# One fused transformer kernel: values stored ahead of keys, the integer weight rounded ahead of the first fold, adapter rows gathered, and GpSimd scaling the probabilities of tiles 3 to 7

## The chip, the cores and the metric

The kernel runs on one core of one Trainium2 chip. The metric is the device time of one execution in microseconds (us); it is 129.36 us before the change (median of 3 runs, 129.12 to 129.6).

## What is computed

The input `x` holds 4 sequences of 256 tokens with 256 features. Two residual steps follow each other. The first is attention with a paged key and value cache behind an integer product, the second a projection with a low-rank adapter for each sequence behind a small mixture layer. Cut to what matters:

```python
q, k, v = x@Wq.T, x@Wk.T, x@Wv.T            # 8 query heads, 4 key heads of 32
q, k = rope(rms(q), pos), rope(rms(k), pos)
k_blocks = k_blocks.at[blk, :, off, :].set(k)   # new rows go into the cache,
v_blocks = v_blocks.at[blk, :, off, :].set(v)   # a later token may overwrite a row
k_all, v_all = k_blocks[block_tables], v_blocks[block_tables]
p = softmax(where(allowed, q @ k_all.T * SCALE, -inf))   # window of 128 positions
y = (p @ v_all) @ Wo.T
yq, wq = round(y / y_scale), round(weight / w_scale)   # by row, max |.| / 127
x = x + (yq @ wq.T) * y_scale * w_scale + bias
h = x @ W.T + ((x @ A[adapter].T) @ Bm[adapter].T) * scaling[adapter]
x = x + relu(h @ W_up.T) @ W_down.T + sum(softmax(top2(h @ W_gate.T))) * (h @ W_expert)
```

## The kernel before, in words

The 1024 tokens are eight tiles of 128; tile m belongs to sequence b = m // 2. Every engine has its own list of steps, written out by hand in its block, and semaphores join them: an engine works its list strictly in order, so a step that waits holds back all that stands behind it.

**Opening.** SP and ScalarE (ACT) load the tables, the turned `x` and the weights. TensorE (PE) forms keys and values of a sequence in one bank of `ps_scores` (`keys_values`, L1116), then broadcast rows for the search of the cache (L1135 to L1140), then the queries. ACT squares and copies them. VectorE (DVE) works out which row of the cache each position reads (`m_ge`, `cand`, `m_le`, `win`, `idx`, L847 to L908) and normalises and rotates the keys into `kv_new` (L892 to L897). SP writes `kv_new`, keys and values side by side, in two halves to the DRAM tensor `kv_rows` (L309). GpSimd (POOL) has fetched the older rows of the cache by two indirect loads (L349); ACT reorders them (`old_part`, L548), and SP writes them behind the new rows' place (L303). Only when all of `kv_rows` is written does POOL gather the 12 key and value tiles by indirect loads (`gather`, L394).

**Adapters.** All eight adapters are loaded (`lora_sb`), and `sel` holds for each sequence the scaling on the rows of its own adapter and zero on the others (L836). ACT scales the 128 adapter rows by it (`a_sel`, L561). PE multiplies `Bm` and `W` into `W_up`, `W_expert` and `W_gate` once (`projected_weight`, `projected_adapters`), and then, for each sequence, `adapter(b)` multiplies `a_sel` into the product; ACT copies that to `w_comp` (`adapter_part`, L603), and POOL adds the common part (`adapted_weight`, L390).

**A tile.** `scores(m)` on PE; ACT copies one half of each score row to `folded` and DVE folds the other half in by a mask (`fold`, L609 and L958); DVE takes the maximum (L965); ACT takes the exponentials with their sum (`exps`, L619, eight heads of 128 columns); DVE scales by the inverse sum (`normalise`, L972); PE turns the result (`turn_probs`), ACT copies it (L627), POOL clears a triangle (`older`, L429), and PE multiplies by the values (`attend`). Then come `output`, `quantise` (L979 to L985), `turn_rounded`, `int_product`, `residual` (L996, L1000), `turn_x1`, `up`, `expert`, `gate`, `gated`, `shared` and `finished` (L1025). The integer weight is rounded by DVE in `int_weight` (L932 to L940), which stands behind `maximum(1)`. POOL also adds the bias to `x` (`bias`, L374).

The helper `mm` is L1111 and `turn` is L1114, so nearly all of PE's rows carry one of these two lines; they are told apart by their tiles.

Of the kernel before, what the change touches and what calls it, by code (L numbers as in the profile page):

```python
# [27 lines left out]
P = 128  # L28
# [11 lines left out]
RB = 32  # L40
# [32 lines left out]
C_ADAPT = C_ROWS_H + 1  # L73
C_INTS = C_ADAPT + 1
C_NORM = C_INTS + 2 * B
POOL_ADDS = (0, 1, 2, 3)
# [4 lines left out]
W_1, W_B, W_UP, W_EXP, W_GATE = 0, D, D + P, 2 * D + P, 3 * D + P  # L81
# [6 lines left out]
I_LEN, NINT = NBLK, NBLK + 1  # L88
L_A, L_S, NLORA = 0, D, D + 1


def build(nc, x, x_turned, k_blocks, v_blocks, w_qkv_in, w_rest_in, w_int, lora, tables, bias_in, consts, out):
    with ExitStack() as ctx:
# [3 lines left out]
        def sem(name):  # L97
            return ctx.enter_context(nc.semaphore(name))
# [22 lines left out]
        lora_sb = sb("lora_sb", [P, NLORA])  # L121
# [7 lines left out]
        a_sel = sb("a_sel", [P, B, D])  # L129
# [106 lines left out]
        old_in, old_out, new_out = sem("old_in"), sem("old_out"), sem("new_out")  # L236
# [12 lines left out]
        dve_sel, act_sel, pe_eff, act_eff, pool_eff = sem("dve_sel"), sem("act_sel"), sem("pe_eff"), sem("act_eff"), sem("pool_eff")  # L249
# [5 lines left out]
        act_exp, dve_probs, pe_pT = sem("act_exp"), sem("dve_probs"), sem("pe_pT")  # L255
        act_pT, pool_pT, pool_vd = sem("act_pT"), sem("pool_pT"), sem("pool_vd")
# [26 lines left out]
        def _(sp):  # L283
# [8 lines left out]
            sp.dma_start(lora_sb[:, :], lora).then_inc(lora_in, 16)  # L292
# [3 lines left out]
            sp.dma_start(bias_bc[:, :], dram_view(bias_in, [[0, P], [1, D]])).then_inc(row_in, 16)  # L296

            sp.dma_start(w_rest[:, :, W_O:], rest[:, :, W_O:]).then_inc(wrest_in[1], 16)
            sp.wait_ge(old_in, 32)
            sp.dma_start(x_tok[:, :, :], x.rearrange("b (u p) d -> p (b u) d", p=P)).then_inc(x_in, 16)  # L300

            sp.wait_ge(act_old, 2)
            sp.dma_start(kv_rows[NEW:, :].rearrange("(s o) c -> s o c", o=BLOCK), old_rows).then_inc(old_out, 16)  # L303
            sp.wait_ge(act_kv, 2 * B)
            rows = kv_rows[0:NEW, :].rearrange("(p n) c -> p n c", n=NT)
# [17 lines left out]
        def _(pool):  # L323
# [24 lines left out]
            for dst, cache in ((old_k, k_blocks), (old_v, v_blocks)):  # L348
                pool.indirect_dma_start(out=dst, out_offset=None, in_=cache.rearrange("n g o d -> n (g o d)"),  # L349
                                        in_offset=bass.IndirectOffsetOnAxis(ap=idx_h[0:B * HB, 0:1], axis=0)  # L350
                                        ).then_inc(old_in, 16)
# [19 lines left out]
            def bias(half):  # L371

                tiles = slice(half * (NT // 2), (half + 1) * (NT // 2))
# [1223 lines left out]
```

## Time and profile before

| | |
|---|---|
| time, median of 3 runs | 129.36 us |
| time of the profiled execution | 129.06 us |
| its span | 127.3 us |
| around the span (129.06 - 127.3) | 1.76 us |
| busy: PE, DVE, ACT, POOL | 106.6, 102.4, 85.5, 64.3 us |
| PE's clock granted over the span | 0.96 |

The span is what the views below cut up; what lies around it is added to get the time. Busy time is a mean over stages with different limits: in some stretches PE is never idle, in others it waits for DVE or for a load. The profile also names, for each idle stretch of an engine, what ended it (its releaser), and follows the work that ended last back through these releasers: that is the chain.

### The profile page before, as it was taken

The page shows a single profiled execution, that of the slowest core. Times are in us where ns is not written, and L with a number is a line of the kernel's source. Part 1 is how long each engine was busy: PE and PEld are TensorE (multiplying, and loading weights), DVE is VectorE, ACT ScalarE, POOL GpSimd, SP SyncE. Part 2 cuts the span into 40 slices and gives each one's busy share as a digit, 9 for nine tenths or more (in the row PEclk, how much of TensorE's full clock was granted, in tenths as well). Part 3 has the DMA queues.
Part 4 walks back from the last instruction along what each step waited for, and adds up shares of the span by engine and source line. Part 5 has one row for each costly group of instructions (what it writes and reads, how often), then busy time and mean ns, then how long its engine had stood idle before and what let it go on. Part 6 is the DMA issues. An engine that isn't in the chain of part 4 may idle for free.

```text
span 127.3 us, 2323 instructions
## 1 busy us (share of the span) xinstructions
PE 106.6 (84%) x735; PEld 74.7 (59%) x735; DVE 102.4 (80%) x230; ACT 85.5 (67%) x271; POOL 64.3 (50%) x69
## 2 busy tenths in 40 slices
PE   6989999992969943159895985999998999999990
PEld 2378988461435431057554464776677687688880
DVE  0896699999967999995979999898969878647652
ACT  2747619996155999808998994979897594434330
POOL 8795970000577899805891799930620360550000
PEclk9999999999689999855999999999999999999999
DMA  3999997554042301000210000000000200200022
GB/s 98 299 364 253 184 295 255 136 199 184 1 117 88 115 9 31 10 5 0 68 58 0 0 5 0 3 0 5 0 0 3 88 0 0 82 0 8 0 82 82
DMA packets 6412, 9.95 MB, mean 78 GB/s; under 512 B 752, under 2 KB 5140, under 8 KB 6292
## 3 DMA queue, kind: packets, MB, share of 16 engines
q1 hardware_dynamic: 5008, 6.99, 17.6%
q0 software_dynamic: 704, 2.16, 6.4%
q10 hardware_dynamic: 688, 0.66, 1.6%
q8 instruction: 6, 0.10, 0.3%
q14 instruction: 6, 0.05, 0.1%
HBM read 7.12 MB, written 2.69 MB: 77 GB/s over the span
## 4 chain that ended last, share of the span: by engine, by line
PE 44%; DVE 29%; DMA 12%; ACT 8%; issue 3%; POOL 1%; SPq 1%; DVEq 0%; POOLq 0%
PE ps_spare L1111 15%; PE ps_turn L1111 12%; PE ps_scores L1111 9%; PE ps_turn L1114 7%; DMA kv_rows<-kv_new 5%; DVE probs L972 5%; DMA xT<-in_x_turned 4%; ACT probs L619 4%; DVE w_i L938 3%; DMA kv<-kv_rows,idx 2%; DVE folded L958 2%; DVE neg_max L965 2%; DVE xT L1000 1%; ACT folded L609 1%; PE ps_spare L1114 1%
## 5 line engine op out<-in xcount | busy, mean ns | idle before, releaser
L619 ACT ACTIVATE probs<-folded,neg_max 128x128 f32<-128x128 f32 x64 | 24.8, 394 | 0.0
L429 POOL TENSOR_SCALAR_AFFINE_SELECT turned<-turned 128x1024 f32<-128x1024 f32 x8 | 8.7, 1094 | 27.7 <-ACT turned L627 27.7
L394 POOL DMA_INDIRECT kv<-kv_rows,idx x12 | 12.1, 1007 | 17.6 <-DMA kv_rows<-kv_new 14.7
L1114 PE MATMUL ps_turn<-cst,probs 128*128 128x128 f32 x64 | 9.6, 299 | 4.6 <-DVE probs L972 4.6
L627 ACT COPY turned<-ps_turn 128x1024 f32<-128x1024 f32 x8 | 8.1, 1012 | 7.6 <-PE ps_turn L1114 7.4
L958 DVE COPY_PREDICATED folded<-cst,ps_scores 128x512 f32<-128x512 uint32 x16 | 11.0, 727 | 2.6 <-ACT folded L609 2.5
L972 DVE TENSOR_TENSOR probs<-probs,rden 128x1024 f32<-128x1024 f32 x8 | 12.5, 1557 | 0.3
L619 ACT ACTIVATION_READ_ACCUMULATOR probs<-folded,neg_max 128x1 f32 x64 | 12.3, 193 | 0.0
L1114 PEld LDWEIGHTS ps_turn<-cst,probs 128*128 128x128 f32 x64 | 7.9, 155 | 7.3 <-issue 6.1
L1111 PE MATMUL ps_scores<-w_qkv,xT 128*128 128x256 f32 x48 | 11.0, 382 | 0.4 <-DMA xT<-in_x_turned 0.4
L1111 PEld LDWEIGHTS ps_scores<-w_qkv,xT 128*128 128x128 f32 x48 | 9.0, 190 | 2.0 <-issue 0.9
L965 DVE TENSOR_REDUCE neg_max<-folded 128x8 f32<-128x1024 f32 x8 | 9.7, 1209 | 0.1
L609 ACT COPY folded<-ps_scores 128x512 f32<-128x512 f32 x16 | 8.9, 586 | 1.2 <-PE ps_scores L1111 1.1
L390 POOL TENSOR_TENSOR w_comp<-w_comp,w_proj 128x1024 f32<-128x1024 f32 x4 | 9.6, 2403 | 0.0
L1111 PE MATMUL ps_scores<-kT,qT 32*128 32x256 f32 x128 | 9.2, 406 | 0.0
L1111 PEld LDWEIGHTS ps_spare<-k_raw,w_comp 128*128 128x128 f32 x56 | 7.2, 191 | 0.7 <-issue 0.4
L1111 PE MATMUL ps_spare<-k_raw,w_comp 128*128 128x128 f32 x56 | 7.5, 277 | 0.0
L1111 PEld LDWEIGHTS ps_scores<-kT,qT 32*128 32x128 f32 x128 | 6.8, 201 | 0.6
L1111 PE MATMUL ps_spare<-ones 128*128 128x512 bf16 x15 | 5.5, 548 | 1.0 <-POOL ones L332 1.0
L1111 PE MATMUL ps_spare<-w_comp,k_raw 128*128 128x264 f32 x20 | 5.4, 392 | 0.2 <-ACT yT L641 0.2
L1111 PE MATMUL ps_spare<-w_rest,kv_new 128*128 128x256 f32 x16 | 4.2, 386 | 1.4 <-DVE xT L1000 1.4
L1111 PE MATMUL ps_scores<-b_proj,a_sel 128*128 128x512 f32 x8 | 5.2, 786 | 0.0
(237 smaller groups left out, 272.4 us busy)
## 6 DMA issues: line engine op xcount, KB each, us to landing
xT<-in_x_turned SPq DMA_DIRECT2D x4, 256.0 KB, 5.6
x_tok<-in_x SPq DMA_DIRECT2D x1, 1024.0 KB, 5.5
kv_rows<-kv_new SPq DMA_DIRECT2D x2, 512.0 KB, 6.3
w_rest<-in_w_rest SPq DMA_DIRECT2D x1, 904.0 KB, 11.9
out_x<-xT SPq DMA_DIRECT2D x3, 256.0 KB, 2.1
kv_rows<-turned SPq DMA_DIRECT2D x1, 576.0 KB
w_qkv<-in_w_qkv ACTq DMA_DIRECT2D x2, 256.0 KB, 4.2
w_rest<-in_w_rest SPq DMA_DIRECT2D x1, 512.0 KB, 12.0
```

What stands on the lines that cost most here:

```text
L390: pool.tensor_tensor(w_comp[:, b, :, 0:X_GATE], w_comp[:, b, :, 0:X_GATE], w_proj[:, :, 0:X_GATE], ALU.add).then_inc(pool_eff, 1)
L394: pool.indirect_dma_start(out=kv[:, b, c, :], out_offset=None, in_=kv_rows[:, :], in_offset=bass.IndirectOffsetOnAxis(ap=idx[:, c, b:b + 1 ...
L429: pool.affine_select(pT_old[:, m % 2, :, :], pT_all[:, m % 2, :, :], pattern=[[0, H], [-1, P]], compare_op=ALU.is_gt, fill=0.0, base=0, ch ...
L609: nc.scalar.copy(folded[:, n % 2, 4 * k:4 * k + 4, :], ps_scores[:, 2 * k:2 * k + 2, :].rearrange("p g (i k) -> p (g i) k", i=GS)[:, :, P: ...
L619: nc.scalar.activation(probs[:, n % 2, h, :], folded[:, n % 2, h, :], ACT.Exp, bias=neg_max[:, n % 2, h:h + 1], accum_out=den[:, n % 2, h: ...
L627: nc.scalar.copy(pT_all[:, m % 2, :, :].rearrange("p h t -> p (h t)"), ps_turn[:, :, :].rearrange("p k t -> p (k t)")).then_inc(act_pT, 1)
L938: last = dve.tensor_scalar(w_i[:, c, :], w_i[:, c, :], w_inv[:, c:c + 1], MAGIC, ALU.mult, ALU.add)
L958: dve.copy_predicated(folded[:, n % 2, 4 * k:4 * k + 4, :], cst[:, C_OLD:C_OLD + P].bitcast(U32).unsqueeze(1).to_broadcast([P, H // 2, P]) ...
L965: dve.tensor_reduce(neg_max[:, n % 2, :], folded[:, n % 2, :, :], AX.X, ALU.max, negate=True).then_inc(dve_max, 1)
L972: dve.tensor_tensor(probs[:, q, :, :], probs[:, q, :, :], rden[:, q, :].unsqueeze(2).to_broadcast([P, H, P]), ALU.mult).then_inc(dve_probs, 1)
L1111: return nc.tensor.matmul(out_, lhsT, rhs, start=start, stop=stop)
L1114: return nc.tensor.transpose(out_, in_, ident)
```

## The change

It has seven parts.

1. The values' half of `kv_new` is written to `kv_rows` as soon as ACT has copied it, and only the keys' halves wait for DVE. The older rows are written from ACT's queue, ACT reorders them ahead of the keys' square root, and each of the two parts waits for its own load. The loads of `bias_bc`, of the last part of `w_rest` and of `x_tok` move behind the arrival of the first sequence's last gather.
2. PE forms the search rows behind two sequences of keys and values instead of three. DVE's product of the two masks moves ahead of the keys' variance.
3. The adapter rows of the four sequences (16 rows for each, in 32 partitions) are gathered by one indirect load with index `ab_i`. `Bm` is turned by PE (two transposes, copied by ACT to `b_turned`). `a_sel` with its four scalings goes; the scaling and a zero for the 16 unused partitions are in `live`. `adapters(d)` multiplies the four sequences at once, each on its own 32 partitions, and replaces the four `adapter(b)`.
4. DVE rounds the integer weight ahead of the first fold, without the clamp.
5. For tiles 3 to 7 DVE only takes the inverse sum, and POOL scales the probabilities.
6. The orders of all four lists from there on are rewritten, with `adapted_gates` now behind `scores(4)`.
7. POOL's `value_step(1)` and `value_step(2)`, `bias`, `adapted_weight` and `rotate_scale_q(3)` stand at other places between the `older` steps.

```diff
+            sp.wait_ge(act_kv, 2 * B)
+            sp.dma_start(rows[:, :, P:], kv_new[:, :, P:]).then_inc(new_out, 16)
             for k in range(2):
                 sp.wait_ge(dve_k, k + 1)
                 tiles = slice(NT // 2 * k, NT // 2 * (k + 1))
-                sp.dma_start(rows[:, tiles, :], kv_new[:, tiles, :]).then_inc(new_out, 16)
+                sp.dma_start(rows[:, tiles, 0:P], kv_new[:, tiles, 0:P]).then_inc(new_out, 16)
+
+            sp.wait_ge(kv_end[0], 16)
+            sp.dma_start(w_rest[:, :, W_O:], rest[:, :, W_O:]).then_inc(wrest_in[1], 16)
+            sp.dma_start(bias_bc[:, :], dram_view(bias_in, [[0, P], [1, D]])).then_inc(row_in, 16)
+            sp.dma_start(x_tok[:, :, :], x.rearrange("b (u p) d -> p (b u) d", p=P)).then_inc(x_in, 16)
...
+            pool.wait_ge(dve_adapt, 1)
+            pool.indirect_dma_start(out=ab_sel[:, :], out_offset=None, in_=lora,
+                                    in_offset=bass.IndirectOffsetOnAxis(ap=ab_i[:, 0:1], axis=0)).then_inc(lora_in, 16)
...
+            def normalise(m):
+
+                q = m % 2
+                pool.wait_ge(dve_rden, POOL_NORM.index(m) + 1)
+                pool.tensor_tensor(probs[:, q, :, :], probs[:, q, :, :],
+                                   rden[:, q, :].unsqueeze(2).to_broadcast([P, H, P]), ALU.mult).then_inc(pool_probs, 1)
...
+            old_part(0, old_k)
+            old_part(1, old_v)
+            act.wait_ge(act_old, 2)
+            act.dma_start(kv_rows[NEW:, :].rearrange("(s o) c -> s o c", o=BLOCK), old_rows).then_inc(old_out, 16)
             act.wait_ge(dve_var, 1)
             nc.scalar.activation(std[:, 0:NT * G], var[:, 0:NT * G], ACT.Sqrt).then_inc(act_std, 1)
-            act.wait_ge(old_in, 32)
-            old_part(0, old_k)
-            old_part(1, old_v)
+            act.wait_ge(pe_bT, 1)
+            nc.scalar.copy(b_turned[:, :, :].rearrange("p c k -> p (c k)"), ps_turn[:, 0, 0:D]).then_inc(act_bT, 1)
...
             def normalise(m):
                 q = m % 2
                 dve.wait_ge(act_exp, H * (m + 1))
-                link(dve.reciprocal(rden[:, q, :], den[:, q, :]))
+                inverse_sum = dve.reciprocal(rden[:, q, :], den[:, q, :])
+                if m in POOL_NORM:
+                    inverse_sum.then_inc(dve_rden, 1)
+                    return
+                link(inverse_sum)
...
             variance_rest()
+            int_weight()
             outside_sequence(0)
             query_step(1)
             fold(0, 0)
             fold(0, 1)
+            maximum(0)
             outside_sequence(1)
-            maximum(0)
             fold(1, 0)
             fold(1, 1)
             maximum(1)
-            int_weight()
+            outside_sequence(2)
             normalise(0)
...
-            def adapter(b, pair):
-
-                pe.wait_ge(act_sel, b + 1)
+            def adapters(d, pairs):
+
                 pe.wait_ge(act_ww, 2)
-                for d in range(DC):
-                    last = mm(pair[:, d, :], a_sel[:, b, d * P:(d + 1) * P], b_proj[:, :], stop=(b in POOL_ADDS))
...
+                for b in range(B):
+                    rows = slice(b * RB, (b + 1) * RB)
+                    last = mm(pairs[b // 2][:, b % 2, :], ab_sel[rows, L_A + d * P:L_A + (d + 1) * P], b_proj[rows, :])
                 last.then_inc(pe_eff, 1)
```

PE's list from the search rows to the first matmul of the projected weight, first before and then with the change (`abe` and `v_diag` make the search rows, `w_qkv,xT` to `ps_scores` keys and values while in banks 0 to 3, then with `ps_spare` the queries):

```order
L1111 MATMUL ps_scores<-w_qkv,xT 128x256 [waits xT_in2]
L1111 MATMUL ps_scores<-w_qkv,xT 128x256 x3
L1111 MATMUL ps_turn<-cst,abe 128x128 [waits dve_rows,masks_in]
L1111 MATMUL ps_turn<-cst,abe 128x128 x2
L1111 MATMUL ps_turn<-v_diag,in_row 128x4 x3
L1111 MATMUL ps_scores<-w_qkv,xT 128x256 [waits xT_in3]
L1111 MATMUL ps_scores<-w_qkv,xT 128x256 x3
L1111 MATMUL ps_spare<-w_qkv,xT 128x256 [waits wq_in]
```

```order
L1135 MATMUL ps_turn<-cst,abe 128x128 [waits dve_rows,masks_in]
L1135 MATMUL ps_turn<-cst,abe 128x128 x2
L1135 MATMUL ps_turn<-v_diag,in_row 128x4 x3
L1135 MATMUL ps_scores<-w_qkv,xT 128x256 [waits xT_in2]
L1135 MATMUL ps_scores<-w_qkv,xT 128x256 x3
L1135 MATMUL ps_scores<-w_qkv,xT 128x256 [waits xT_in3]
L1135 MATMUL ps_scores<-w_qkv,xT 128x256 x3
L1138 MATMUL ps_turn<-cst,ab_sel 128x128 [waits dve_rid,lora_in]
L1138 MATMUL ps_turn<-cst,ab_sel 128x128
L1135 MATMUL ps_spare<-w_qkv,xT 128x256 [waits wq_in]
```

The search rows now stand ahead of the third sequence's keys and values, and all of the queries stand behind two transposes that wait for the gathered adapter rows.

ACT's list from the last adapter product to the second tile's exponentials, before and with the change (`w_comp` is `adapter_part`, `folded` is `fold`, `kT` and `qT` are keys and queries):

```order
L535 COPY kT<-ps_spare 128x128 [waits pe_kT]
L603 COPY w_comp<-ps_turn 128x2x512 [waits pe_eff]
L609 COPY folded<-ps_scores 128x512 [waits pe_scores] x2
L682 ACT_TABLE_LOAD
L682 ACTIVATE exp_ahead<-cst 128x1
L603 COPY w_comp<-ps_spare 128x2x512 [waits pe_eff]
L527 COPY kT<-ps_turn 128x384 [waits pe_kT]
L609 COPY folded<-ps_scores 128x512 [waits pe_scores] x2
L520 COPY qT<-ps_spare 128x512 [waits pe_qT]
```

```order
L560 COPY kT<-ps_turn 128x128 [waits pe_kT]
L628 COPY w_comp<-ps_scores 128x2x512 [waits pe_eff] x2
L628 COPY w_comp<-ps_turn 128x2x512 [waits pe_eff]
L628 COPY w_comp<-ps_spare 128x2x512 [waits pe_eff]
L634 COPY folded<-ps_scores 128x512 [waits pe_scores] x2
L706 ACT_TABLE_LOAD
L706 ACTIVATE exp_ahead<-cst 128x1
L552 COPY kT<-ps_spare 128x384 [waits pe_kT]
L545 COPY qT<-ps_turn 128x512 [waits pe_qT]
L643 ACTIVATE probs,den<-folded,neg_max 128x128 [waits dve_max]
```

All four copies of `w_comp` now stand between the last keys' copy and the first fold, where one stood.

POOL's list from tile 3 on, with the change (`probs` is `normalise`, `turned` is `older`, `w_comp` is `adapted_weight`); before, there was no row of `probs` on POOL:

```order
L441 TENSOR_TENSOR probs<-probs,rden 128x1024
L449 AFFINE_SELECT turned<-turned 128x1024
L434 TENSOR_TENSOR v_diff<-kv 128x256
L449 AFFINE_SELECT turned<-turned 128x1024
L441 TENSOR_TENSOR probs<-probs,rden 128x1024
L403 TENSOR_TENSOR w_comp<-w_comp,w_proj 128x2x512
L449 AFFINE_SELECT turned<-turned 128x1024
L441 TENSOR_TENSOR probs<-probs,rden 128x1024
```

Each scaling now shares one list with the `older` and `adapted_weight` steps around it.

## Rows read from the trace of the kernel before

**Rows 1.** The page, its span
```profile
span 127.3 us, 2323 instructions
```

**Rows 2.** Windows: stretch, length, busy PE, PEld, DVE, ACT, POOL (instructions), clock, DMA share, GB/s
```profile
37.50:55.40 17.90, 10.10 (x86) 5.65 (x86) 16.63 (x24) 14.11 (x46) 14.53 (x14) 0.94 0.17 51
65.40:78.30 12.90, 9.60 (x90) 5.64 (x86) 12.63 (x18) 11.83 (x38) 9.32 (x8) 1.00 0.01 1
78.30:124.20 45.90, 45.12 (x349) 34.73 (x349) 35.20 (x100) 28.91 (x108) 15.31 (x10) 1.00 0.06 19
124.20:127.30 3.10, 0.00 (x0) 0.00 (x0) 0.85 (x2) 0.00 (x0) 0.00 (x0) 1.00 0.24 85
```

**Rows 3.** The chain that ended last: start, length, what
```profile
25.26 6.99 DMA kv_rows<-kv_new
...
33.03 1.27 POOL kv L394
...
37.53 0.41 PE ps_spare L1114 x2
...
49.10 3.92 DVE w_i L938 x2
...
53.04 0.83 DVE w_i L940
...
55.39 1.94 PE ps_turn L1114 x8
...
62.44 2.89 ACT probs L619 x15
```

**Rows 4.** The waits of DVE: who waited for whom, us in total, times, longest
```profile
DVE abe_bc L841 <- PE ps_turn L1111: 2.0, 1, 2.0
...
DVE rstd L862 <- ACT std L570: 1.1, 1, 1.1
```

**Rows 5.** DMA issues: tensor, queue, count, KB each, median us to landing
```profile
kv_rows<-kv_new SPq DMA_DIRECT2D x2, 512.0 KB, 6.3
out_x<-xT SPq DMA_DIRECT2D x3, 256.0 KB, 2.1
...
probs<-in_v_blocks,idx_h POOLq DMA_INDIRECT x1, 10.2
```

**Rows 6.** Timeline of the opening: start, length, engine, line, operation, tiles
```profile
6.36 0.91 POOL L349 DMA_INDIRECT probs<-in_v_blocks,idx_h  x1 [0.30 <-issue]
15.32 3.62 PE L1111 MATMUL ps_spare<-w_qkv,xT 128*128 128x256 f32 x16
21.21 1.89 ACT L548 COPY turned<-probs 36x2048 f32<-36x2048 f32 x1
25.16 0.57 DVE L899 TENSOR_TENSOR m_ge<-m_ge,m_le 128x816 bf16<-128x816 bf16 x1
25.66 3.12 PE L1111 MATMUL ps_scores<-w_rest 128*128 128x512 f32 x16
```

**Rows 7.** Timeline around the first folds
```profile
39.93 1.03 PE L1111 MATMUL ps_scores<-kT,qT 32*128 32x256 f32 x16
39.97 1.02 ACT L603 COPY w_comp<-ps_turn 128x1024 f32<-128x1024 f32 x1
40.89 1.98 PE L1111 MATMUL ps_spare<-b_proj,a_sel 128*128 128x512 f32 x4
41.04 1.07 ACT L609 COPY folded<-ps_scores 128x512 f32<-128x512 f32 x2
42.13 1.28 ACT L682 ACT_TABLE_LOAD   x1
```

**Rows 8.** Timeline of POOL and DVE together
```profile
54.02 1.23 DVE L972 TENSOR_TENSOR probs<-probs,rden 128x1024 f32<-128x1024 f32 x1
...
64.90 2.36 POOL L374 TENSOR_TENSOR x_tok<-x_tok,bias_bc 128x1024 f32<-128x1024 f32 x1
...
65.60 2.75 DVE L972 TENSOR_TENSOR probs<-probs,rden 128x1024 f32<-128x1024 f32 x1
```

More of the change, by code:

```diff
@@ L452, in _ @@
             bias(0)
+            adapted_weight(0)
+            bias(1)
+            value_step(1)
+            normalise(3)
             older(2)
[L454 removed]
+            value_step(2)
+            older(3)
+            normalise(4)
             adapted_weight(1)
[L456 to L457 removed]
             older(4)
[L459 removed]
+            normalise(5)
+            adapted_weight(2)
+            normalise(6)
             older(5)
             older(6)
[L462 removed]
+            value_step(3)
+            normalise(7)
             older(7)
@@ L717, in _ @@
             fold(5, 1)
-            turned_probs(3)
-            turned_x1(1, bB)
-            exps(4, H // 2, H)
-            turned_rounded(2, bB)
-            gate(0)
-            keys(3, bA)
-            queries(3, bT1)
+            turned_probs(2)
+            exps(4, 0, H // 2)
+            keys(3, bT0)
+            gate(0)
+            turned_x1(1, bT1)
+            up(0, bA)
+            exps(4, H // 2, H)
+            turned_probs(3)
+            attended(2, bB)
+            fold(6, 0)
@@ L1064, in _ @@
             normalise(4)
-            residual(2, bT0)
-            fold(6, 0)
-            finished(0, bT1)
-            fold(6, 1)
-            normalise(5)
-            gated(1, bB)
-            maximum(6)
-            quantise(3, bA)
+            finished(0, bA)
+            quantise(2, bT0)
+            fold(6, 0)
+            fold(6, 1)
+            quantise(3, bA)
+            normalise(5)
+            maximum(6)
+            residual(2, bT0)
+            gate_in(1, bT1)
+            gated(1, bT1)
@@ L1089, in _ @@
+            quantise(4, bA)
+            gated(2, bB)
+            fold(7, 1)
+            maximum(7)
+            quantise(5, bT1)
+            finished(2, bB)
+            gate_in(3, bT0)
+            normalise(7)
+            residual(4, bA)
+            gated(3, bT0)
+            finished(3, bT1)
+            quantise(6, bB)
             residual(5, bA)
-            quantise(6, bB)
             gate_in(4, bT1)
+            residual(6, bA)
+            quantise(7, bT0)
             gated(4, bT1)
-            quantise(7, bT0)
@@ L1140, in _ @@
             last.then_inc(pe_rows, 1)
+            keys_values(2)
             keys_values(3)
+            pe.wait_ge(lora_in, 16)
+            pe.wait_ge(dve_rid, 1)
+            for c in range(DC):
+                last = turn(ps_turn[:, 0, c * P:(c + 1) * P], ab_sel[:, L_B + c * P:L_B + (c + 1) * P])
+            last.then_inc(pe_bT, 1)
             pe.wait_ge(wq_in, 16)
@@ new lines, in _ @@
+            queries(3, bB)
+            adapted_gates()
+            pe.wait_ge(act_yT, 1)
+            output(1, bT1)
+            pe.wait_ge(act_qT, 4)
+            int_product(0, bB)
+            scores(5)
+            pe.wait_ge(act_oT, 2)
+            turn_rounded(1, bT0)
+            pe.wait_ge(dve_x1, 1)
+            turn_x1(0, bB)
+            pe.wait_ge(act_yT, 2)
+            pe.wait_ge(dve_yround, 2)
+            turn_probs(2)
+            pe.wait_ge(act_x1T, 1)
+            expert(0, bB)
@@ new lines, in _ @@
+            pe.wait_ge(act_pT, 3)
+            int_product(1, bT1)
+            keys(3, bT0)
+            pe.wait_ge(act_gates, 1)
+            up(0, bA)
+            pe.wait_ge(dve_x1, 2)
+            turn_x1(1, bT1)
+            scores(6)
+            pe.wait_ge(act_kT, 5)
+            pe.wait_ge(act_x1T, 2)
+            turn_probs(3)
+            pe.wait_ge(dve_moe, 1)
+            attend(2, bB)
+            pe.wait_ge(act_u, 1)
+            shared(0, bA)
+            pe.wait_ge(act_pT, 4)
+            output(2, bT0)
```

529 lines of the change are left out of this document (232 added, 297 removed).

## The prediction

> **What bounds the kernel now.** I read the windows first [rows 2], then the chain of waits [rows 3], then single stretches. The windows show two regimes. From 78.3 us to 124.2 us PE is busy for 45.12 of 45.9 us: nothing but less PE work, or an earlier start, shortens that. From 65.4 to 78.3 it is busy for 9.60 of 12.9 us, and from 37.5 to 55.4 for only 10.10 of 17.9 us, while DVE has 16.63 and ACT 14.11. The last 3.1 us hold no PE work at all. The chain names what sits ahead of PE: the key store, issued at 25.26 us and landing 6.99 us later, POOL's first gather at 33.03, the first keys on PE at 37.53, and then DVE's rounding of the integer weight from 49.10 to 53.87, with PE's first turned probabilities behind it at 55.39 [rows 3]. So the question is how far the opening and that stall shrink, and whether PE's 54.7 us of work after 65.4 us (9.60 + 45.12, with 4.1 us idle between) still run without more holes.
>
> **The opening, DVE and the store.** DVE waits 2.0 us for the search rows [rows 4]; they stand behind 24 matmuls of keys and values, and now behind 16. Sixteen of them take 3.62 us [rows 6], so the eight that step back free 1.8 us. I take 1.5, since DVE's own part is ready only a little earlier. DVE then reads the search rows at about 12.2 us instead of 13.7. The mask product moves in front and gives 0.57 us back [rows 6]. Keys are ready 0.9 us earlier, their second store issued at 24.4. That store carried 1 MB in two halves beside 576 KB of old rows. Now 512 KB remain. Bounds: 2.1 us, as for a 256 KB store on quiet queues, and 6.99 as now [rows 3, 5]. I take 3.3, near the lower end, because the values leave at about 16.7 us and the old rows at about 21 (two reorderings of 1.89 us each [rows 6] behind ACT's last copy at 16.7). The latter fits just ahead of the square root, which DVE asks for at 22. So the stores land at 27.7 and POOL gathers from 28.5, not 33.03: 4.5 us earlier, and the first keys could be turned at 33.0, not 37.53.
>
> **The opening, PE.** They won't be. PE now needs the gathered adapter rows ahead of the queries. That load is third on POOL's queue; the second was issued at 6.36 and took 10.2 us [rows 5, 6]. The third is issued at 7.6 and, with the same 10 us, lands at 17.5; PE arrives at 15.7 (12.1 + 3.6 for the two sequences). Bounds: nothing, if it lands by 15.7, and 4 us more if the queue drains one load after another. Behind it stand the transposes (0.5), 7.2 us of queries (twice 3.62), 3.6 of the projected weight and 3.1 of the projected adapters [rows 6], so 31.9; ACT's three copies take until 33.3, and the first joint adapter product 1.0. This price is taken from the scores, whose sixteen 32-row passes of 256 columns take 1.03 us [rows 7]; by bounds it is 1.0, if the four sequences run beside each other, and 3.9 if they don't (four matmuls at 1.98 us for two). So first keys at 34.3: 3.2 us are won, not 4.5. Queries and last keys follow to 36.3.
>
> Then the rewritten list of ACT gives most of it back: two copies of `w_comp` of 1.02 us each stand ahead of the first scores and two more ahead of the first fold [rows 7], three more than before there. First fold at 40.4, against 41.04: **0.6 us won** so far. What is not lost: the third and fourth copy no longer come later.
>
> **The stall behind the first folds.** The rounding leaves its place. The two rows of 3.92 and 0.83 us with 0.9 us of small steps ahead of them [rows 3] come to 5.8 us between `maximum(1)` and `normalise(0)`. Its new place, ahead of `outside_sequence(0)`, is where DVE waits 1.1 us for a square root [rows 4]; there I charge 2 us of which nearly all is hidden (cover gone: it costs up to 4, as the rows took beside POOL's long additions). Next in line is ACT. From the first fold on I add its list: folds of 1.07, the table with its first use 1.5, keys and queries 2.2, three tiles of exponentials at 3.2 (the chain's 2.89 us from 62.44 and the first instruction ahead of them [rows 3]), two turned copies at 1.0, the weight 0.95, one attended 0.4. With three more folds that is 40.4 + 1.1 + 1.5 + 18.3 = 61.3. I find no wait longer than 0.2 in it, since probabilities 0 are ready at 50.9 instead of 55.25. So the third tile's exponentials end at **61.5 us, where the chain has 65.33** [rows 3]: 3.8 us won.
>
> **From there to the end.** PE's remaining work was 54.7 us. `adapter(3)` leaves (1.9, by [rows 7]), `adapted_gates` comes in (1.0): 53.8. DVE loses five scalings of 1.23 us [rows 8]; POOL takes them at the price of its bias addition of the same size, 2.36 us [rows 8]. So each turn of probabilities is 1.1 us longer but waits in no queue of DVE. What is late next is DVE's residual: the scaling that began at 65.60 did so 0.7 us behind POOL's addition and lasted 2.75 us instead of 1.23: it ended 1.1 us after POOL did [rows 8]. So a DVE operation with two operands in SBUF stood still while POOL ran. DVE keeps three scalings and eight residual additions of that kind; POOL gets 5 x 2.36 = 11.8 us more, in the very stretch where residuals are due. Through the lists I find residual(1) stopped by `normalise(3)` for 1.7 us, and residual(2) and (3) at risk. On the other side the old holes, PE waiting for DVE's scaling and residual, go. I let the two cancel and keep 4.1 us of idle PE.
>
> The Trainium skill says more on this ("SBUF — State Buffer", section "SBUF: two separate sides"): VectorE and GpSimd share one pair of ports under an exclusive lock, and whichever comes first holds it for its whole instruction. The rows at 64.90 and 65.60 agree. By that rule alone every residual that meets a GpSimd scaling would stand still for up to its full length, and the sum would be the slower rival's below instead of mine.
>
> The later loads of `x_tok`, `w_rest` and `bias_bc` cost nothing: they start at about 34.5 and are wanted at 58 or later. If that cover fails, they delay the second sequence's keys, at 40.4, by the 1 us that ACT has in hand. The clamp's 0.83 us is in the stall above.
>
> **Sum.** 61.5 + 53.8 + 4.1 + 3.1 (the end after PE [rows 2]) = 122.5 us of span against 127.3 [rows 1]; with 1.76 around it 124.3, against 129.06 of the profiled execution. The median of the runs is 0.3 higher than that; I leave the forecast at 124.3.
>
> **Rivals.**
> - *PE closes up.* DVE is relieved of 6 us and the hole shrinks: idle of 1.5 instead of 4.1, and the adapter rows land before PE wants them (-1.8). 124.3 - 4.4 = 119.9. For it: DVE had 12.63 of 12.9 us in the stretch with PE's holes [rows 2]. Against: the longer way over POOL. Chance 0.14.
> - *The opening doesn't get shorter.* The adapter gather lands at 21.5, and all that follows is 4 us later: 128.3. Or the stores take their 6.99 us: gathers from 32.1, first keys at 36.5, +2.2: 126.5. For it: DMA was slow to serve POOL's queue [rows 5]. Against: 1.7 MB of loads leave the queues ahead of it. Chance 0.15.
> - *Slower: the scalings on POOL stop PE.* Place: tiles 3 to 7, between the exponentials and `turn_probs`, and the residuals beside them. If PE loses 2.2 us at each of the five (1.1 of longer scaling, 1.1 of a stopped residual), idle is 11 us: 61.5 + 53.8 + 11 + 3.1 = 129.4, time 131.2. It decides from 8.9 us of idle, 1.8 for each tile. For it: the 2.75 us row; POOL's list, where each scaling can also stand behind an `adapted_weight` of 2.4. Against: PE's list has other tiles' work between. Chance 0.09.
> - The change does all that it says; only the first fold might show that nothing of the earlier gathers arrives, which is in my sum already.
>
> **Numbers.** Forecast 0.62, the others as above. 0.5%, about what a measurement of this kernel can tell from no change, is 128.7 us. Faster by more than that: 0.62 + 0.14 + 0.12 of the late opening, less 0.02 for steps that I sized wrongly at once: 0.86. The same: 0.05. Slower: 0.09. The range goes from 120.3 (most of the first rival) to 128.4 (all of the second, and not the third).
>
> **What would show it.** Right: `abe_bc` starts at about 12; first gather at 28.5; a wait of PE for `ab_sel` of about 2 us; first scores at 38.4; no `w_i` row behind `maximum(1)`; exponentials of tile 2 ending near 61.5; POOL's `probs` rows at 2.4 us each; PE busy for 54 us from there. Wrong: a gather of the adapter rows landing behind 20; stores of more than 5 us; a joint adapter product of 2 us or more; PE waiting for POOL's `probs` for more than 8 us in all; a granted clock below full after 60 us.

## The result, and the profile after

The changed kernel takes **134.05 us** (132.82 to 136.36, four runs) where the kernel before, run beside it, takes 129.24: ratio 1.035 [1.028, 1.041]. It is slower by 3.5%; the forecast was 124.3, and 128.4 was the upper end of the range. The profiled execution took 132.82 us. Medians here are over all runs of a kernel; the ratios leave runs out that something else had disturbed, so two kernels are compared by their ratios.

The page of the changed kernel, its span and the granted clock in 40 slices of 3.3 us each:

```profile
span 131.0 us, 2323 instructions
...
PEclk9999999998555559959995599999999999999999
```

The windows, with the columns of [rows 2], at the places that correspond:

```profile
38.00:48.00 10.00, 7.06 (x53) 4.55 (x50) 6.26 (x9) 7.66 (x18) 9.06 (x10) 0.50 0.66 210
65.40:80.30 14.90, 9.75 (x64) 7.34 (x63) 12.82 (x19) 9.00 (x37) 7.69 (x5) 0.77 0.01 1
80.30:127.90 47.60, 44.19 (x353) 33.59 (x352) 31.69 (x93) 29.25 (x106) 21.99 (x15) 1.00 0.05 18
127.90:131.00 3.10, 0.00 (x0) 0.00 (x0) 0.83 (x2) 0.00 (x0) 0.00 (x0) 0.93 0.24 85
```

The stretch that has PE's holes is now 14.9 us long with 5.15 idle (12.9 and 3.3 before), and the clock is at half, 0.50, for the whole of 38 to 48 us, and again, by the slices, around 57 and from 69 to 75. Behind 80.3 us PE is idle for 3.41 of 47.6 us; before, it was for 0.78 of 45.9 [rows 2]. So the loss lies in both stretches: the first ends 2.0 us later than before, and the second is 1.7 us longer. The chain that ended last passes through them like this:

```profile
24.84 3.66 DMA kv_rows<-kv_new
...
29.28 1.61 POOL kv L407
...
36.19 7.40 DMA kv<-kv_rows,idx
...
43.73 0.87 PE ps_spare L1138 x3
...
51.21 1.21 DVE penalty L972
52.57 1.99 DVE probs L996
...
64.25 2.32 DVE penalty L972
66.72 3.16 DVE probs L996
...
94.30 2.22 DVE xT L1024
...
108.11 1.72 DVE xT L1024
```

The store that took 6.99 us [rows 3] takes 3.66, and the gathers start at 29.28 instead of 33.03. Then a gather of the second sequence takes 7.40 us, beside SP's late loads (a DMA share of 0.92 at 288 GB/s from 39 to 45 us), and from 51 us on DVE is on the chain with operations that are far too long. The last two are residuals, which take 0.42 us when they are free; they stand beside POOL's `adapted_weight(2)` (93.87 to 96.23 us) and its scaling of tile 7 (107.66 to 109.56 us). The timelines of the two engines around 65 us show the rest. First POOL's, of the changed kernel:

```profile
61.80 2.37 POOL L383 TENSOR_TENSOR x_tok<-x_tok,bias_bc 128x1024 f32<-128x1024 f32 x1
64.13 2.36 POOL L403 TENSOR_TENSOR w_comp<-w_comp,w_proj 128x1024 f32<-128x1024 f32 x1
66.45 2.35 POOL L383 TENSOR_TENSOR x_tok<-x_tok,bias_bc 128x1024 f32<-128x1024 f32 x1
68.75 1.72 POOL L434 TENSOR_TENSOR v_diff<-kv 128x256 f32<-128x256 f32 x1
77.67 1.90 POOL L441 TENSOR_TENSOR probs<-probs,rden 128x1024 f32<-128x1024 f32 x1 [7.21 <-DVE rden L991]
```

and DVE's, of the same kernel:

```profile
63.55 0.71 DVE L970 TENSOR_SCALAR penalty<-iota,j_min 128x128 bf16<-128x128 f32 x1
64.18 2.40 DVE L972 TENSOR_SCALAR penalty<-iota,j_max 128x128 bf16<-128x128 f32 x1
66.50 0.19 DVE L991 RECIPROCAL rden<-den 128x8 f32<-128x8 f32 x1
66.72 3.16 DVE L996 TENSOR_TENSOR probs<-probs,rden 128x1024 f32<-128x1024 f32 x1
```

POOL's `bias(0)`, `adapted_weight(0)` and `bias(1)` stand in a row of 7 us. Beside them the two small penalties take 0.71 and 2.40 us (0.27 is what one takes alone, at 65.4 us of the spread kernel below), and the scaling of probabilities 2 takes 3.16, not 1.23 [rows 8]. Both penalties end 0.1 us after one of POOL's additions and the scaling about its own length after the third, so each was held by an addition; together they lost some 4.5 us. The folds of tile 4 stand behind them in DVE's list, and PE stands behind the folds. The longest waits of PE, of the changed kernel (total, times, longest):

```profile
PE ps_scores L1135 <- DVE folded L978: 4.8, 2, 4.0
PE ps_spare L1138 <- DMA kv<-kv_rows,idx: 2.9, 1, 2.9
PE ps_turn L1138 <- DVE probs L996: 2.3, 1, 2.3
```

After the wait of 4.0 us, PE's next sixteen passes of scores take 1.94 us instead of the 1.03 of [rows 7], at half clock. Four suspects follow: the row of additions on POOL, the later loads, the scalings on POOL, and the clock.

### The profile page after: what moved, and what is told of

Same layout as the page of the kernel before. It is cut to its first block, busy times and chain, and to the rows that moved or that the text cites. A ratio compares the mean times of both kernels' runs of the same rounds, so it can differ in the third digit from the quotient of the medians.

```text
span 131.0 us, 2323 instructions
## 1 busy us (share of the span) xinstructions
PE 107.1 (82%) x737; PEld 76.5 (58%) x737; DVE 99.0 (76%) x224; ACT 84.8 (65%) x268; POOL 78.3 (60%) x77
## 4 chain that ended last, share of the span: by engine, by line
PE 43%; DVE 31%; DMA 13%; issue 4%; POOL 4%; ACT 3%; SPq 1%; DVEq 0%; POOLq 0%
PE ps_spare L1135 13%; PE ps_turn L1135 10%; PE ps_scores L1135 10%; PE ps_turn L1138 8%; DMA kv<-kv_rows,idx 6%; POOL kv L407 4%; DMA xT<-in_x_turned 4%; DVE xT L1024 4%; DVE probs L996 4%; DMA kv_rows<-kv_new 3%; DVE penalty L972 3%; DVE folded L978 2%; PE ps_spare L1138 2%; ACT turned L651 2%; DVE rot_b L900 1%
## 5 line engine op out<-in xcount | busy, mean ns | idle before, releaser
L441 POOL TENSOR_TENSOR probs<-probs,rden 128x1024 f32<-128x1024 f32 x5 | 9.6, 1929 | 11.4 <-DVE rden L991 11.4
L643 ACT ACTIVATION_READ_ACCUMULATOR probs<-folded,neg_max 128x1 f32 x64 | 12.8, 199 | 0.0
L1135 PE MATMUL ps_scores<-kT,qT 32*128 32x256 f32 x128 | 11.9, 502 | 0.0
L1135 PEld LDWEIGHTS ps_scores<-kT,qT 32*128 32x128 f32 x128 | 8.6, 252 | 0.9
L1135 PE MATMUL ps_spare<-w_rest,rot_a 128*128 128x256 f32 x28 | 7.2, 387 | 1.5 <-DVE xT L1024 1.5
L1135 PE MATMUL ps_scores<-penalty,ones 1*128 1x512 bf16 x32 | 4.1, 495 | 4.9 <-DVE folded L978 4.8
L1024 DVE TENSOR_TENSOR xT<-kv_new,x_tok 128x256 f32<-128x256 f32 x8 | 7.6, 946 | 0.3
L1135 PEld LDWEIGHTS ps_spare<-k_raw,w_comp 128*128 128x128 f32 x48 | 6.0, 191 | 1.1 <-issue 0.8
L1135 PE MATMUL ps_spare<-k_raw,w_comp 128*128 128x128 f32 x48 | 6.6, 281 | 0.0
L1049 DVE TENSOR_TENSOR xT<-moe,ps_spare 128x256 f32<-128x256 f32 x7 | 2.9, 420 | 4.8 <-PE ps_spare L1135 4.6
```

What stands on the lines that cost most here:

```text
L441: pool.tensor_tensor(probs[:, q, :, :], probs[:, q, :, :], rden[:, q, :].unsqueeze(2).to_broadcast([P, H, P]), ALU.mult).then_inc(pool_pro ...
L643: nc.scalar.activation(probs[:, n % 2, h, :], folded[:, n % 2, h, :], ACT.Exp, bias=neg_max[:, n % 2, h:h + 1], accum_out=den[:, n % 2, h: ...
L1024: dve.tensor_tensor(x1[:, m % 4, :], z_tok[:, q, :], x_bias[:, m, :], ALU.add).then_inc(dve_x1, 1)
L1135: return nc.tensor.matmul(out_, lhsT, rhs, start=start, stop=stop)
```

## The experiments

All were timed beside the kernel before. In this order they take the suspects apart, then price the parts of the change.

**1. The late loads go back to their early place.** The three loads of SP stand ahead of the stores again.

```
             sp.dma_start(w_i[:, :, :], w_int.rearrange("(c p) d -> p c d", p=P)).then_inc(wi_in, 16)
+            sp.dma_start(bias_bc[:, :], dram_view(bias_in, [[0, P], [1, D]])).then_inc(row_in, 16)
+            sp.dma_start(w_rest[:, :, W_O:], rest[:, :, W_O:]).then_inc(wrest_in[1], 16)
+            sp.wait_ge(old_in[1], 16)
+            sp.dma_start(x_tok[:, :, :], x.rearrange("b (u p) d -> p (b u) d", p=P)).then_inc(x_in, 16)
...
-            sp.wait_ge(kv_end[0], 16)
-            sp.dma_start(w_rest[:, :, W_O:], rest[:, :, W_O:]).then_inc(wrest_in[1], 16)
-            sp.dma_start(bias_bc[:, :], dram_view(bias_in, [[0, P], [1, D]])).then_inc(row_in, 16)
-            sp.dma_start(x_tok[:, :, :], x.rearrange("b (u p) d -> p (b u) d", p=P)).then_inc(x_in, 16)
```

> Theory 1, the three late loads: they start at 35.5 us and hold the second sequence's last key gather (7.4 us from issue) and so the keys (PE idle 2.9 us, then a half clock until 48). With them back at their early place the second keys are turned at about 40.5 instead of 43.7, tile 0's exponentials start at about 45 instead of 48.75, and the time falls by 3 to 4 us, to about 130. Theory 2, GpSimd's long additions: the delay is made later, by DVE standing still from 64 to 70 us; the second keys come earlier but the time stays within 1 us of 134. The stores of the values and old rows may land a little later, since the loads are ahead of them: first gather at 29.3 to 31 us.

Measured: 134.53 us, ratio 1.034 [1.024, 1.044], which can't be told from the changed kernel's 1.035. PE no longer waits for the second sequence's gather, but its wait for the folds of DVE is longer instead (its profiled execution was 1.2 us above the median, so the order of the waits is what counts here):

```profile
PE ps_scores L1135 <- DVE folded L978: 6.7, 2, 5.7
```

The second keys are turned at 40.92 us instead of 43.73, as theory 1 had it. But now the first penalty arrives early enough to be held over the whole row of POOL, 61.56 to 68.53 us here (DVE's timeline of this kernel):

```profile
62.68 6.00 DVE L970 TENSOR_SCALAR penalty<-iota,j_min 128x128 bf16<-128x128 f32 x1
```

So what the late loads cost is paid anyway, further on.

**2. All scalings stay on DVE.** `POOL_NORM = ()`, and POOL's `normalise` returns at once; nothing of the computation is left out.

> All eight scalings on DVE, all else as in the change. Theory 3, the scalings on GpSimd stop DVE's residual additions (they last 0.95 us each on the mean, up to 2.2): the residual rows fall to 0.5 us, PE's idle time from 80 us on falls from 3.4 to about 1 us, the time to 131 to 132. Rival: the scalings are off DVE's list at 1.2 us each, and on it they push its other steps back: residuals get shorter but the time stays at 134 or grows to 136.

Measured: 136.09 us, ratio 1.056 [1.049, 1.064]. That is 2.1% slower than the changed kernel, some 2.8 us. The scalings on POOL are a gain, so the price that the slower rival put on them is refuted. Its mechanism is not: the eight residuals take 5.1 us in all here against 7.6 in the changed kernel, so the scalings do stop residuals. But with the scalings in DVE's list they come later, and PE waits 4.2 us for them (`xT`) against 2.4.

**3. POOL's row of additions is taken apart.** Only the order on POOL changes.

```
+            bias(0)
             older(0)
...
             older(1)
-            bias(0)
+            value_step(1)
             adapted_weight(0)
-            bias(1)
-            value_step(1)
             normalise(3)
...
             normalise(4)
+            bias(1)
             adapted_weight(1)
```

> GpSimd's list only: bias(0) ahead of older(0), where GpSimd was idle for 3.5 us, value_step(1) ahead of adapted_weight(0), and bias(1) behind normalise(4). Theory 2: the run of three long additions (61.8 to 68.8 us) stopped DVE's penalty (2.4 instead of 0.3 us) and its scaling of tile 2 (3.16 instead of 1.23), then PE waited 4.0 us for the fold and went to half clock. With one long addition there, the fold of tile 4 ends 3 to 4 us earlier and the time falls to 129 to 131. Theory 1 alone: no change, within 1 us of 134.

Measured: **128.63 us**, ratio 0.993 [0.989, 0.997]: 4.0% below the changed kernel, 5.4 us, for an order in which every operation is the same. The scaling of probabilities 2 is back at its own length; the one addition left there still holds one operation of DVE (timeline of this kernel):

```profile
63.03 2.42 DVE L970 TENSOR_SCALAR penalty<-iota,j_min 128x128 bf16<-128x128 f32 x1
65.37 0.27 DVE L972 TENSOR_SCALAR penalty<-iota,j_max 128x128 bf16<-128x128 f32 x1
...
65.79 1.23 DVE L996 TENSOR_TENSOR probs<-probs,rden 128x1024 f32<-128x1024 f32 x1
```

What the row had cost shows in one window, from the third tile's exponentials to the end of PE's work:

```profile
63.54:123.70 60.16, 53.27 (x431) 40.46 (x423) 43.84 (x111) 39.63 (x146) 28.70 (x18) 1.00 0.04 15
```

Against the changed kernel's profile PE's work is 2.0 us shorter, since no spell of half clock falls into the window, its idle time is 6.9 us instead of 8.6, and the window begins 0.6 us earlier.

**4. Both edits, 1 and 3.**

> Loads early and GpSimd's list spread. If the causes are both real and lie one behind the other, the gains add: 134 less 3.5 less 3.5 is 127, faster than before. If one covers the other, the time is that of the better of the two runs, about 130.

Measured: 130.08 us, ratio 1.003 [0.997, 1.009]: 1% above experiment 3, so the early loads don't help even there. Its clock falls to half in two spells apart, the second from about 48 to 57 us, and PE waits 1.9 us for POOL's third sequence of queries.

**5. Only the penalties move.** The changed kernel, POOL's row kept.

```
             outside_sequence(1)
+            outside_sequence(2)
+            outside_sequence(3)
             fold(1, 0)
...
             maximum(1)
-            outside_sequence(2)
...
             quantise(0, bB)
-            outside_sequence(3)
```

> The changed kernel with one edit on DVE: the penalties of sequences 2 and 3 are made right behind those of sequence 1, at about 44 us, where DVE has nothing to do; POOL's list with its row of three long additions stays. Theory (the row of additions holds whatever DVE operation meets it): the penalty row of 2.40 us is 0.3 to 0.7 us now and out of the way; probabilities 2 can be scaled from 64.1, but POOL's additions still stand there (61.8 to 68.7), so one of the two next operations is stopped instead. Gain 1.5 to 3 us of the 4.8 lost: 131 to 132.5 us. Rival 1 (only the penalty mattered): probabilities 2 take 1.23 us at 64.1, normalise(3) on POOL starts near 73, 129.5 us. Rival 2 (what DVE meets there is no cause, since DVE is late by its own work): within 0.5 us of the changed kernel's 134.05.

Measured: 133.49 us, ratio 1.025 [1.017, 1.033], 1% less than the changed kernel. The two intervals overlap, so a gain isn't shown; the theory's 131 to 132.5 was too much, and the time alone would suit rival 2 nearly as well. The trace tells them apart, by the clearest row of the study. DVE arrives early, at 62.17 us, and stands still until the whole row of POOL is over (timeline of DVE, of this kernel):

```profile
62.17 6.53 DVE L996 TENSOR_TENSOR probs<-probs,rden 128x1024 f32<-128x1024 f32 x1
```

and POOL's of the same kernel:

```profile
60.59 2.38 POOL L383 TENSOR_TENSOR x_tok<-x_tok,bias_bc 128x1024 f32<-128x1024 f32 x1
62.94 2.34 POOL L403 TENSOR_TENSOR w_comp<-w_comp,w_proj 128x1024 f32<-128x1024 f32 x1
65.25 2.33 POOL L383 TENSOR_TENSOR x_tok<-x_tok,bias_bc 128x1024 f32<-128x1024 f32 x1
67.55 1.74 POOL L434 TENSOR_TENSOR v_diff<-kv 128x256 f32<-128x256 f32 x1
```

The scaling ends at 68.70, 1.1 us behind the end of the third addition at 67.58, which is about its own length. The 5.3 us in front are pure waiting; then `v_diff` takes 1.74 us where it takes 0.7 alone: now it is POOL that waits. An operation with two operands in SBUF was held over two ends of POOL's instructions here, at 62.9 and 65.3 us.

**6. Only the second bias addition moves**, behind `normalise(4)`.

> The changed kernel with the second bias addition alone moved behind normalise(4); bias(0) and adapted_weight(0) stay back to back at 61.8 to 66.5, value_step(1) behind them. It splits what the three moves of POOL's list gave together (5.4 us). Theory (each long addition that meets a DVE operation costs about its overlap): the penalty row stays 2.40 us, probabilities 2 start at 66.7 as POOL's addition ends and take 1.23 instead of 3.16: 1.9 us less, 132.1 us. Rival (POOL's own list was the bottleneck, its work for tile 3 queued behind the additions): normalise(3) waits for DVE's rden by 7 us in the changed kernel, so POOL has slack, and this rival expects nothing beyond 0.3 us from DVE's side but 2.4 us from POOL's: normalise(3) starts 2.4 us earlier with probabilities 2 still at 3.16.

Measured: 133.04 us over four runs that scatter from 131.11 to 134.41, with no interval to be had; a gain of 1 to 3 us, the theory's 132.1 among them. By the trace the theory was wrong in one detail. The first penalty, not the second, is the long one, and it lasts until POOL's row of two and the `v_diff` behind it are over, at 67.5 us (DVE's timeline of this kernel):

```profile
63.39 4.15 DVE L970 TENSOR_SCALAR penalty<-iota,j_min 128x128 bf16<-128x128 f32 x1
```

and probabilities 2 start at 67.88, for 1.23 us. The rival's scaling of 3.16 us did not come; `normalise(3)` starts 1.3 us earlier, at 76.38, not 2.4.

**7. The clock.** On the kernel of experiment 3, five products that nobody reads keep PE busy where it waits.

```
             pe.wait_ge(act_q, 4)
+            for _ in range(2):
+                mm(bA[:, 0:4 * P], ident, w_rest[:, 0, 0:4 * P])
...
             pe.wait_ge(act_eff, 4)
+            for _ in range(3):
+                mm(bA[:, 0:4 * P], ident, w_rest[:, 0, 0:4 * P])
```

> The spread kernel (bias_spread, 128.63 us, half clock from 32 to 35 and from 38.8 to 48.5) with five idle products on PE that nobody reads: two of 128x512 where PE waits for w_proj (30.5 to 32.1), three where it waits for the second sequence's keys (40.2 to 43.3). Theory (the half clock follows the holes of PE): the granted clock stays at full there, adapters(0) take 1.1 instead of 2.09 us, scores(1) 1.05 instead of 1.92, second turned queries 0.66 instead of 1.06; the gathers still end at 43.3, so 0.9 to 1.5 us are won behind it if PE's scores are what the folds wait for: 127.3. Rival (the DMA and POOL set the pace there): rows shorten, the time stays at 128.6 +- 0.3. Against both: the idle products stand in the way and add up to 1 us, if the clock falls in spite of them (each takes 1.7 us then).

Measured: 129.05 us, ratio 0.995 [0.991, 0.999]: the same as experiment 3. The clock stays at full until 54 us, and the rows shorten as expected. The first joint adapter product and the second scores, of this kernel:

```profile
32.42 1.14 PE L1135 MATMUL ps_scores<-b_proj,ab_sel 32*128 32x512 f32 x8
...
44.16 1.03 PE L1135 MATMUL ps_scores<-kT,qT 32*128 32x256 f32 x16
...
53.19 1.40 PE L1138 MATMUL ps_turn<-cst,probs 128*128 128x128 f32 x8 [2.52 <-DVE probs L996]
54.52 0.61 PE L1135 MATMUL ps_scores<-penalty,ones 1*128 1x512 bf16 x4
54.92 1.92 PE L1135 MATMUL ps_scores<-kT,qT 32*128 32x256 f32 x16
```

What is won is lost again behind: PE stands for 2.52 us in front of DVE's first scaling, and the half clock comes there, at 54 to 60 us, with the fourth scores at 1.92 us. The rival held.

**8. More spreading.** On experiment 3: the penalties as in 5, and `bias(0)` behind `older(0)` and the last two gathers.

> The spread kernel with both of: the penalties of sequences 2 and 3 made right behind those of sequence 1 (DVE idle there), and bias(0) behind older(0) and the last two gathers, so that no long addition stands beside probabilities 1. Theory (lock): probabilities 1 take 1.23 instead of 2.76 us and the second turn of probabilities starts 1.5 to 2 us earlier; the penalty row of 2.42 us at 63.03 is gone, so probabilities 2 start near 63.5; but adapted_weight(0) (63.0 to 65.4) is still there and may hold them. 2 to 3.5 us less than 128.63: 125.1 to 126.6. Rival (ACT's list decides from 60 to 70 us, with exponentials 2 at 60.4 to 63.6 and 3 to 69): at most 1 us.

Measured: **127.34 us**, ratio 0.978 [0.969, 0.988], 1.5% or 2 us below experiment 3 by the ratios and 1.3 by the medians, between the rival's 1 us and the theory's 2. The rows are the theory's: probabilities 1 are scaled in 1.22 us, no penalty stands beside the additions, and the third tile's exponentials end at 61.7 us.

**9. The same for the residuals.** On experiment 8, on DVE `residual(1)` ahead of the reciprocal of `normalise(3)`, on POOL `adapted_weight(2)` behind `older(5)`.

```
+            residual(1, bT1)
             normalise(3)
-            residual(1, bT1)
...
             normalise(5)
-            adapted_weight(2)
             normalise(6)
             older(5)
+            adapted_weight(2)
```

> The kernel of spread_more (127.34 us) with two more orders: on DVE residual(1) ahead of the reciprocal of tile 3, so that POOL's normalise(3) starts behind it, and on POOL adapted_weight(2) behind normalise(6) and older(5). Theory (lock): the residual rows of 1.41 us (72.13) and 2.46 us (88.28) fall to about 0.42 to 1.0, PE's waits for xT (1.5, 0.9 and 0.3 us) go for the most part: 1 to 2 us less, 125.3 to 126.3. Rival (PE waits there for another row of the same time): 127.3 +- 0.4, with PE's waits under other names.

Measured: **125.03 us** (124.55 to 125.4), ratio 0.967 [0.962, 0.971], 1.2% below experiment 8, with intervals that just meet, and 3.3% below the kernel before. Two residual rows show where the gain is. In experiment 8 the first took 1.41 us, at 72.13, beside POOL's scaling of tile 3, and the second 2.46, beside `adapted_weight(2)` (DVE's timeline of that kernel):

```profile
88.28 2.46 DVE L1024 TENSOR_TENSOR xT<-kv_new,x_tok 128x256 f32<-128x256 f32 x1
```

In experiment 9 (its DVE timeline) both are free:

```profile
72.14 0.42 DVE L1024 TENSOR_TENSOR xT<-kv_new,x_tok 128x256 f32<-128x256 f32 x1
72.48 0.20 DVE L991 RECIPROCAL rden<-den 128x8 f32<-128x8 f32 x1
...
87.83 0.42 DVE L1024 TENSOR_TENSOR xT<-kv_new,x_tok 128x256 f32<-128x256 f32 x1
```

One window of it, from the third tile's exponentials to the end of PE's work, answers to the forecast's terms:

```profile
61.80:120.00 58.20, 53.39 (x431) 40.49 (x431) 39.98 (x110) 39.58 (x146) 31.86 (x21) 1.00 0.04 15
```

**10 to 12. The parts of the change, undone one by one on the kernel of experiment 8**, where no row of additions hides them: all scalings on DVE; keys and values in joint stores again; the rounding of the weight back behind `maximum(1)`.

```
-POOL_NORM = (3, 4, 5, 6, 7)
+POOL_NORM = ()
```

> The kernel of spread_more with all eight scalings on DVE (GpSimd scales none; nothing is left out). It prices the move of five scalings without the row of additions. Theory: DVE gets 5 x 1.23 = 6.2 us more between 70 and 105 us, where it had 2 to 3 us of slack for each tile, and keeps meeting POOL's two-operand additions: 1 to 2.5 us slower than 127.34, so 128.3 to 129.8. Rival (the scalings on GpSimd only hurt, by stopping the residuals): as fast or up to 1 us faster, 126.3 to 127.3, with PE's wait for xT below 2 us.

```
-            sp.dma_start(rows[:, :, P:], kv_new[:, :, P:]).then_inc(new_out, 16)
...
-                sp.dma_start(rows[:, tiles, 0:P], kv_new[:, tiles, 0:P]).then_inc(new_out, 16)
+                sp.dma_start(rows[:, tiles, :], kv_new[:, tiles, :]).then_inc(new_out, 16)
```

> The kernel of spread_more with keys and values stored together again in two halves of tiles behind the keys (512 KB each, as before the change), the old rows still first from ACT's queue. Theory (the store of the values ahead is what shortens the opening): the second store lands 5 to 7 us behind its issue at 24.3 instead of 3.5, the first gather starts at 31 to 32 instead of 29.3, and all behind it is later by about as much less PE's and ACT's slack there of about 1: 128.3 to 129.8 us. Rival (the search's index and not the store is what the gathers wait for, ready at 27.8): first gather within 0.5 us of 29.3 and 127.3 +- 0.4.

```
-            int_weight()
             outside_sequence(0)
...
             maximum(1)
+            int_weight()
             normalise(0)
```

> The kernel of spread_more with DVE's rounding of the integer weight back between maximum(1) and the scaling of probabilities 0 (PE's and ACT's orders unchanged). The prediction gave this step 3.8 us at the third tile's exponentials. Theory: the rows of w_i take 4.8 to 6 us at about 50 us, the first turned probabilities move from 52 to 57 and 2.5 to 4.5 us of it arrive at the end: 129.8 to 131.8 us. Rival (ACT and the locks set the pace there, so that DVE's hole is paid anyway): at most 1.5 us, below 128.9.

| undone on experiment 8 | time | ratio to the kernel before | against 0.978 |
|---|---|---|---|
| scalings on POOL (10) | 130.65 | 0.997 [0.991, 1.003] | +1.9%, 2.5 us (medians 3.3) |
| values stored ahead (11) | 129.23 | no interval | 1 to 2 us, see below |
| rounding early (12) | 130.86 | 1.013 [1.008, 1.017] | +3.5%, 4.5 us (medians 3.5) |

Experiment 10 is, by its ratio, at the upper end of its theory. Of experiment 11 the medians differ by 1.9 us, but its runs scatter from 127.61 to 130.05 and the profiled ones differ by 1.65 (128.64 against 126.99); the stores took 4.4 us each instead of 3.5, and the first gather started 0.9 us later, at 30.13 and not at 31 to 32 as in the theory:

```profile
30.13 1.25 POOL L406 DMA_INDIRECT kv<-kv_rows,idx  x1 [7.87 <-DMA kv_rows<-kv_new]
```

against, in experiment 8,

```profile
29.20 1.08 POOL L407 DMA_INDIRECT kv<-kv_rows,idx  x1 [6.79 <-DMA kv_rows<-kv_new]
```

So the values ahead are worth 1 to 2 us, of which the gathers show 0.9; the exact size stays open. Experiment 12 gives the step that the forecast rested on: PE waits 3.0 us for the rounded weight, the first scaling starts at 54.17 instead of 50.46 (3.7 us), the third tile's exponentials end 3.2 us later, and 3.5 to 4.5 us arrive at the end, in the upper half of its theory.

## Why the prediction was wrong

The forecast's sum was 61.5 + 53.8 + 4.1 + 3.1 = 122.5 us of span. The changed kernel's profile has, from one window each,

```profile
64.10:127.90 63.80, 55.24 (x431) 41.95 (x423) 45.81 (x112) 39.46 (x146) 30.98 (x20) 0.95 0.04 14
```

that is 64.1 + 55.2 + 8.6 + 3.1 = 131.0. Term by term:

- **The opening held**, the joint product in it by luck. Search rows at 12.27 us (12.2), first gather at 29.28 (28.5), PE's wait for the adapter rows 1.1 us (1.8), first scores at 38.44 (38.4), first fold at 40.86 (40.4).
- **The joint adapter product** took 2.09 us, not 1.0. The size was right at full clock, 1.14 by experiment 7; what the sum lacked is that PE stands idle for 1.57 us just before, and that the clock is at half behind it. It began at 32.16 us and not at 33.3, and so two errors of 1.1 us cancelled.
- **"The later loads cost nothing" was wrong as a statement and right in its effect.** It had them start at 34.5 us and cost at most the 1 us in hand. They start at 35.48, their transfers run beside the second sequence's gather, and its keys come at 43.73, not 40.4. But that alone is not what set the time: experiments 1 and 4 undo it and win nothing.
- **61.5 became 64.1.** "I find no wait longer than 0.2, since probabilities 0 are ready at 50.9": they were ready at 54.56, with a penalty of 1.21 us and a scaling of 1.99 on the chain instead of 0.27 and 1.23. Experiments 8 and 9, with the same late keys and the same half clock from 38 to 48 us but fewer held operations, reach 61.7. So what the rounding gives was sized about rightly: 3.8 us forecast at this point with 0.6 of the opening in it, 3.2 by experiment 12.
- **53.8 of PE work became 55.2**, because of the half clock behind the long hole; at full clock it is 53.3 to 53.4 (experiments 3 and 9).
- **The step that failed is "I let the two cancel and keep 4.1 us of idle PE".** It became 8.6, 5.2 up to 80.3 us and 3.4 behind. The prediction had read the mechanism off [rows 8] and then searched only DVE's residuals against POOL's scalings for it. The new row of three additions on POOL, 7 us long, belongs to part 7 of the change, and nothing in the prediction asks which DVE operation would meet it. It was the penalties and the scaling of tile 2, ahead of the fold that PE waits for. Taking the row apart is worth 5.4 us of the 9.7 us missed, through all three terms; the rest of the spreading (experiments 8 and 9) 3.4 more by the ratios.
- **The stopped residuals**, which were to cancel against the old holes, did not. `residual(1)` took 1.41 us beside `normalise(3)`, two later ones 2.21 and 1.72, and all eight 7.6 us where they took 4.2 before. The one of 2.21 was held by `adapted_weight(2)` and not by a scaling.
- **The price of POOL's scaling** was too high: 1.93 us on the mean, not 2.36.
- **The slower rival** had the right sign and the wrong place: it blamed the scalings, and they gain 2.5 to 2.8 us net of the residuals that they stop (experiments 2 and 10).

In experiment 9 the terms read 61.8 + 53.4 + 4.8 + 3.1 = 123.1 us, and 125.03 in time. So the change with a few steps of POOL and DVE in other places reaches 4.3 us of the forecast's 5. How much of that belongs to the change is open: no run gives the kernel before such an order, and there, too, a scaling stands beside a bias addition for 2.75 us [rows 8], and the rounding's row of 3.92 us [rows 3], beside `adapted_weight(0)` at 50.5 to 52.9 us, takes 1.28 in experiment 12.

The Trainium skill says, in the section "SBUF: two separate sides" of "SBUF — State Buffer", that VectorE and GpSimd share a port pair under an exclusive lock, which concerns DVE operations with two SBUF inputs or in a two-port mode, and that whoever starts first has it "for the whole instruction". The traces agree for scalings and residuals, which have two tiles in SBUF as inputs. The penalties, with one, are held too (2.40 us for 0.27), and no run here shows in which mode they work. A fold pair and a reduction kept 1.35 and 1.22 us beside POOL's rotations (47.8 to 50.4 us in experiment 5). Where POOL's instructions follow each other without a gap, the traces show both: in the changed kernel DVE got in behind single additions, at 64.2 and 66.5 us, and in experiment 5 it waited for 5.3 us, over more than the whole of one instruction.

## What to carry to other kernels

When a change moves long operations of GpSimd, write the two lists, GpSimd's and VectorE's, side by side in time and mark every pair of two-operand operations that meet. A row of GpSimd additions without a gap can hold one VectorE operation to its end (5.3 us in experiment 5) or several in turn (4.5 us in the changed kernel), and what matters is who stands behind the VectorE operation that meets it: here a fold that PE waited for. Put such work where VectorE folds, reduces or waits; and before giving up a slower change, undo its parts one by one on a version whose orders fit, since here they were worth 3.5 to 4.5, 2.5 to 3.3 and 1 to 2 us while the whole lost 4.8.

## What the runs showed of the hardware that was not expected

- A DVE scaling of 1.23 us was held for 5.3 us over three POOL additions that follow each other, and got in ahead of POOL's subtraction behind them. In experiment 6 the penalty waited for that subtraction too. In the changed kernel a penalty that came 0.6 us before the end of the first addition was let in there. Who is let in at the end of a POOL instruction is open.
- A penalty of 128x128, with one tile as its input, is held as the two-operand ones are: 0.27 us free, 2.40, 2.42, 4.15 and 6.00 us beside additions.
- POOL's scaling of 128x1024 takes 1.90 us where its bias addition of the same size takes 2.37.
- PE's low clock moved to another place with the holes instead of going away: keeping PE busy from 30 to 43 us kept it at full there, and it fell at 54 us, behind the next hole of 2.5 us, at no gain in time.
